# A graph layer over 100,000 nodes on one core: prologue and last stage reordered

**Trace summary.** How to read it: one execution, slowest core, us unless ns; L and a number is a source line. 1 busy time by engine, 2 the same in 40 slices (tenths; PEclk the granted TensorE clock), 3 DMA queues, 4 the chain that set the end, 5 groups by cost and what they waited for, 6 DMA issues and landing times. The chain is left out here.

```text
span 965.6 us, 13488 instructions
## 1 busy us (share of the span) xinstructions
PE 812.4 (84%) x3801; PEld 503.8 (52%) x3801; DVE 862.2 (89%) x1746; ACT 773.8 (80%) x1602; POOL 632.3 (65%) x604
## 2 busy tenths in 40 slices
PE   1177889899999998998999998998999999999871
PEld 0034555555555555655655655655655555555550
DVE  4859799999999999999999999999999999999851
ACT  1178698889889889889889889889888988989930
POOL 5777136777767767776777777776777777762134
PEclk9999899999999999999999999999999999999996
DMA  4343432532542533543444444344354254252211
GB/s 134 76 143 94 157 111 82 185 123 83 188 124 85 188 125 100 174 125 117 158 124 134 142 138 142 121 157 142 103 181 131 88 189 126 86 189 86 98 60 36
DMA packets 45911, 121.74 MB, mean 126 GB/s; under 512 B 14738, under 2 KB 17752, under 8 KB 39694
## 3 DMA queue, kind: packets, MB, share of 16 engines
q1 hardware_dynamic: 27022, 102.82, 30.8%
q0 software_dynamic: 18816, 18.07, 8.2%
HBM read 82.23 MB, written 39.85 MB: 126 GB/s over the span
## 5 line engine op out<-in xcount | busy, mean ns | idle before, releaser
L439 POOL DMA_INDIRECT XG<-in_x,GIDX x392 | 405.1, 1033 | 200.8 <-issue 113.4
L1155 PE MATMUL GATE<-HT,DW 128*128 128x512 f32 x784 | 373.7, 614 | 30.1 <-ACT HT L940 25.7
L444 POOL DMA_INDIRECT out<-RES,FIRST_SIDX x196 | 223.1, 1138 | 114.3 <-issue 59.2
L940 ACT ACTIVATE XN<-X,SHIFT,RSTD 128x64 f32<-128x64 f32 x784 | 270.2, 434 | 0.6
L1155 PEld LDWEIGHTS GATE<-HT,DW 128*128 128x128 f32 x784 | 140.0, 194 | 189.3 <-issue 98.4
L940 ACT ACTIVATE NN<-U,DB 128x512 f32<-128x512 f32 x98 | 70.8, 722 | 80.7 <-DVE U L595 80.7
L1216 PE MATMUL EP<-SW,HOT 128*128 128x256 f32 x392 | 100.6, 379 | 0.0
L545 DVE BATCH_NORM_STATS2 STATS<-X 128x6 f32<-128x128 f32 x392 | 86.0, 286 | 8.9 <-DMA X<-in_x 8.9
L586 DVE SCALAR_TENSOR_TENSOR T<-GATE,DB,SR 128x512 f32<-128x512 f32 x98 | 73.1, 746 | 22.9 <-ACT SR L940 22.9
L1216 PEld LDWEIGHTS EP<-SW,HOT 128*128 128x128 f32 x392 | 74.8, 191 | 13.4
L1164 PEld LDWEIGHTS TOUT<-ID,ZH 128*128 128x128 f32 x392 | 45.1, 141 | 61.9 <-issue 57.1
(11 more groups left out here) (169 smaller groups left out, 1329.5 us busy)
## 6 DMA issues: line engine op xcount, KB each, us to landing
SEG<-seg_rows SPq DMA_DIRECT2D x25, 1536.0 KB, 6.8
X<-in_x SPq DMA_DIRECT2D x24, 1024.0 KB, 7.6
out<-OUT SPq DMA_DIRECT2D x24, 1024.0 KB, 5.1
parked<-RES SPq DMA_DIRECT2D x25, 256.0 KB
XG<-in_x,GIDX POOLq DMA_INDIRECT x392
out<-RES,FIRST_SIDX POOLq DMA_INDIRECT x196
ATT<-attr_rows SPq DMA_DIRECT2D x75, 30.0 KB
attr_rows<-X SPq DMA_DIRECT2D x1, 750.0 KB
```

The source lines that it names most:

```text
L439: pool.indirect_dma_start(XG[b.slot][:, t, w, :], None, x, bass.IndirectOffsetOnAxis(GIDX[:, at:at + 1], 0)).then_inc(gathered[b.slot], 16)
L444: pool.indirect_dma_start(out, bass.IndirectOffsetOnAxis(index[:, at + t:at + t + 1], 0), results[:, t, :], None, bounds_check=bound, oob_ ...
L940: return act.activation(out_, in_, func, **kw)
L1155: mm(GATE[:, g, :], DW[:, g, :], HT[c % 2][:, :], start=True, stop=True).then_inc(q["gates_done"], 1)
```

**Timings so far.**

- median of 3 runs: 967.31 us (965.35 to 968.4)
- the profiled execution, its time / its span: 967.29 us / 965.6 us
- VectorE (DVE) busy: 862.2 us, 89%
- TensorE (PE) busy: 812.4 us, 84%
- ScalarE (ACT) busy: 773.8 us, 80%
- GpSimd (POOL) busy: 632.3 us, 65%
- mean granted clock of TensorE: 0.984

**Computes.**

```python
h = maximum(layernorm(x), 0)
m = h @ weight
ew = edge_attr[:, 3:4]
ea = (edge_attr[:, :3] @ W_e + b_e) * ew
e = concat([m[dst] * ew, m[src] * ew, ea]) @ W_pre + b_pre
mean, mn, mx, std = segment statistics of e over dst       # 0 where a node has no edge, std sqrt(1e-5)
agg = concat([mean, mn, mx, std])
o = concat([m, agg, agg * amp, agg * amp * att]) @ W_post + b_post   # amp, att: from log(degree + 1)
r, z, n = the gates of a GRU with input o and state h
out = x + (1 - z) * n + z * h
```

**Patch.**

- The inputs come on two queues (SyncE's and ScalarE's), the weights ahead of the first block's rows, which are loaded in two halves. Separate semaphores for each kind of load take the place of one for all.
- The preparation is cut into functions and spread: constants are zeroed on VectorE, weight copies go to ScalarE, and the bias parts, the scatter rows and the cast of the block keys go to GpSimd, behind the gathers of the first two blocks. Its products lie in other accumulators, and the 9 small loads of the message weights become one.
- Block 0 has no stage of its own any more: its rows, its edges' first half and the beginning of block 1 are interleaved with the making of the edge tables.
- The last stage has an order of its own. The GRU of block 23's edges, block 24's rows and block 24's edges run interleaved; block 24's edge path uses the accumulators `TOUT` and `GATE`, which its two chunks leave free. The scatters of block 23 no longer wait for the last dense store.

The core of the diff:

```diff
-        SETUP_LOADS = 16 * len(loads)
+        weights = [(CHP, by_channel), (ROWP[:, ALL_TILES:ROW_COLS], by_row[:, ALL_TILES:ROW_COLS]), ]
+        WEIGHT_LOADS = 16 * (len(weights) + 2)
         block = ctx.enter_context(nc.Block())
 
         def spread(ap, n):
@@ -303,40 +310,24 @@
         @block.sync
         def _(sp):
             sp.dma_start(GIDX[:, :], gidx).then_inc(q["index_loaded"], 16)
-            sp.dma_start(X[0][:, :, :], rows(x, 0)).then_inc(x_loaded[0], 16)
+            for to, of in weights:
+                sp.dma_start(to, of).then_inc(q["weights_loaded"], 16)
+            head = slice(0, GROUPS // 2)
+            tail = slice(GROUPS // 2, GROUPS)
+            sp.dma_start(X[0][:, head, :], rows(x, 0)[:, head, :]).then_inc(q["x_head"], 16)
+            sp.dma_start(X[0][:, tail, :], rows(x, 0)[:, tail, :]).then_inc(x_loaded[0], 16)
             sp.dma_start(ID[:, :], ident).then_inc(q["ident_loaded"], 16)
-            for to, of in loads:
-                sp.dma_start(to, of).then_inc(q["setup_loaded"], 16)
+            sp.dma_start(EW, by_row[:, 0:ALL_TILES]).then_inc(q["attr_loaded"], 16)
+            sp.dma_start(KB, key_b).then_inc(q["key_b_loaded"], 16)
 
             sp.wait_ge(q["flags_made"], 1)
-            sp.dma_start(wau_rows, WAUP[:, :, :]).then_inc(q["split_saved"], 16)
-            sp.wait_ge(q["flags_made"], 2)
-            sp.dma_start(bias_rows, BPART[:, :, :]).then_inc(q["split_saved"], 16)
-            sp.wait_ge(q["split_saved"], 32)
-            sp.wait_ge(q["zeroed"], 1)
-            n = 0
-            for j in range(PARTS):
-                for i in range(PARTS):
...
-            sp.wait_ge(q["flags_made"], 3)
-            sp.dma_start(seg_rows[0:2, :, :].rearrange("k p c -> p k c"), SEG_A).then_inc(q["split_saved"], 16)
-
-            sp.wait_ge(q["flags_made"], 4)
+            sp.dma_start(seg_rows[0:2, :, :].rearrange("k p c -> p k c"), SEG_A).then_inc(q["seg_saved"], 16)
+            sp.wait_ge(q["wau_split"], 1)
+            for i in range(PARTS):
+                sp.dma_start(wau_rows[:, i, :, :].rearrange("j r c -> r j c"), WAUP[:, :, :]).then_inc(q["wau_saved"], 16)
+            sp.wait_ge(q["counts_made"], 1)
+            sp.dma_start(seg_rows[2, :, :], SEG_I).then_inc(q["seg_saved"], 16)
             sp.dma_start(cnt_rows, CNT_R[:, :]).then_inc(q["cnt_saved"], 16)
-            sp.dma_start(seg_rows[2, :, :], SEG_I).then_inc(q["split_saved"], 16)
-            sp.wait_ge(q["cnt_saved"], 16)
-            counts = cnt_rows.rearrange("p c -> (p c)").rearrange("(a t p) -> t a p", a=2, p=P)
...
@@ -387,10 +378,27 @@
                 else:
                     sp.dma_start(rows(out, LAST_START, LAST_GROUPS), OUT[:, 0:LAST_GROUPS, :]).then_inc(stored[i.par], 16)
 
+            sp.wait_ge(q["seg_saved"], 32)
+            load_segments(At(None, 0))
+            sp.wait_ge(q["wau_saved"], 16 * PARTS)
+            sp.wait_ge(q["zeroed"], 1)
+            sp.dma_start(WAUG[0:PARTS * PARTS * AR, :], wau_rows.rearrange("j i r c -> (j i r) c")).then_inc(q["wau_loaded"], 16)
+            sp.wait_ge(q["attr_split"], 1)
+            sp.dma_start(attr_rows.rearrange("k p c -> p k c"), APART[:, :, :, :].rearrange("p i k c -> p (i k) c"))\
+                .then_inc(q["attr_saved"], 16)
+            sp.wait_ge(q["cnt_saved"], 16)
+            counts = cnt_rows.rearrange("p c -> (p c)").rearrange("(a t p) -> t a p", a=2, p=P)
+            sp.dma_start(CNT_T[:, :, :], counts).then_inc(q["cnt_loaded"], 16)
+            sp.wait_ge(q["att_zeroed"], 1)
+            sp.wait_ge(q["attr_saved"], 16)
             load_attributes(At(None, 0))
-            load_segments(At(None, 0))
             load_next(At(None, 0))
             load_segments(At(None, 1))
+            sp.wait_ge(q["bias_split"], 1)
+            sp.dma_start(bias_rows, BPART[:, :, :]).then_inc(q["bias_saved"], 16)
+            sp.wait_ge(q["bias_saved"], 16)
+            for a in range(2):
+                sp.dma_start(SBIAS[0:PARTS, a, :], bias_rows[0, :, :]).then_inc(q["bias_loaded"], 16)
             step(At(None, 0), more=False)
...
@@ -408,17 +416,10 @@
 
         @block.gpsimd
         def _(pool):
+            pool.memset(EPSC[:, :], EPS)
+            pool.memset(ONE[:, :], 1.0).then_inc(q["ones_made"], 1)
             pool.memset(ATT[0][:, :], 0.0)
-            pool.memset(ATT[1][:, :], 0.0)
-            pool.memset(WAUG[:, :], 0.0)
-            pool.memset(SBIAS[:, :, :], 0.0)
-            pool.memset(ONESB[:, :], 1.0)
-            pool.memset(DW[:, :, :], 0.0)
-            pool.memset(SW[:, :], 0.0)
...
@@ -447,7 +448,7 @@
 
             def scatter(b, final=False, tiles=TILES):
                 pool.wait_ge(q["res_done"], b.times(1, 1))
-                pool.wait_ge(q["blocks_final"], BLOCKS if final else b.times(1, 2))
+                pool.wait_ge(q["blocks_final"], min(b.off + 2, BLOCKS - 1) if not final else BLOCKS)
                 rows_to_out(FIRST_SIDX, TILES * b.off, RES[b.par], scattered[b.par], tiles)
...
+            def post_weights():
+                pool.wait_ge(q["weights_loaded"], WEIGHT_LOADS)
+                for w in (OW1, OW2):
+                    last = pool.tensor_tensor(w[:, 0:C], w[:, 0:C], w[:, 2 * C:3 * C], ALU.add)
+                last.then_inc(q["post_added"], 1)
+
+            def bias_parts():
+
+                pool.wait_ge(q["act_prep"], 1)
+                pool.tensor_tensor(BROW[:, 0:2 * C], BIR[:, 0:2 * C], BHR[:, 0:2 * C], ALU.add)
+                pool.tensor_copy(BROW[:, 2 * C:3 * C], BHR[:, 2 * C:3 * C])
+                link(pool.tensor_tensor(BROW[:, 3 * C:4 * C], BIR[:, 2 * C:3 * C], BPOST[:, 2 * C:3 * C], ALU.add))
+                link(pool.tensor_tensor(BROW[:, 0:2 * C], BROW[:, 0:2 * C], BPOST[:, 0:2 * C], ALU.add))
+                for i in range(PARTS):
+                    link(pool.tensor_copy(BPART[:, i, :], BROW[:, :] if i == 0 else BRES[:, :]))
+                    if i < PARTS - 1:
+                        link(pool.tensor_tensor(BRES[:, :], BROW[:, :] if i == 0 else BRES[:, :], BPART[:, i, :], ALU.subtract))
+                pool.sem_inc(q["bias_split"], 1)
+
+            def scatter_rows():
+
+                pool.wait_ge(q["keys_loaded"], 16)
+                pool.tensor_copy(KLF[:, :], KL[:, :])
+                link(pool.tensor_copy(W1[:, :], NL[:, :]))
+                link(pool.tensor_tensor(W1[:, :], KLF[:, :], W1[:, :], ALU.subtract))
+                link(pool.tensor_scalar(W1[:, :], W1[:, :], 0.0, float(OUT_OF_RANGE), ALU.is_equal, ALU.mult))
+                link(pool.tensor_tensor(W1[:, :], W1[:, :], KLF[:, :], ALU.add))
+                pool.tensor_copy(SIDX[:, :], W1[:, :]).then_inc(q["sidx_made"], 1)
+
+            def block_keys():
+
+                pool.wait_ge(q["key_b_loaded"], 16)
+                pool.tensor_copy(KBF, KB).then_inc(q["keys_cast"], 1)
+
             first = At(None, 0)
             gather(first, 0)
             gather(first, 1)
             gather(first.next(), 0)
             gather(first.next(), 1)
+            post_weights()
+            bias_parts()
+            scatter_rows()
+            block_keys()
             for k in range(BLOCKS):
                 step(At(None, k))
             before_last, last = At(None, BLOCKS - 2), At(None, BLOCKS - 1)
-            scatter(before_last, final=True)
+            scatter(before_last)
             scatter(last, final=True, tiles=LAST_TILES)
             any_late = pool.value_load(LATE[0:1, BLOCKS:BLOCKS + 1], min_val=0, max_val=1)
...
+            b0, b1 = At(None, 0), At(None, 1)
+            zeros()
+            no_edges()
+            row_stats(b0, 0)
+            message_root()
+            row_stats(b0, 1)
+            bias_vector()
+            row_stats(b0, 2)
+            row_stats(b0, 3)
+            gate_weights()
+            flags()
+            first_rstd()
+            shifts(b0)
+            run_starts()
+            attr_products()
+            carries()
+            attr_part(0)
+            attr_rest(0)
+            counts()
+            wau_parts()
+            reset_n(b0, 0)
+            input_n(b0, 0)
+            attr_part(1)
+            attr_rest(1)
+            after("attr")
+            copy(APART[:, 2, :, :], AE[:, :, :]).then_inc(q["attr_split"], 1)
+            keep_old(b0, 0)
+            take_new(b0, 0)
+            reset_n(b0, 1)
+            input_n(b0, 1)
             edge_stats(b0)
+            keep_old(b0, 1)
...
+            add_x(b0, 0)
+            reset_n(b0, 2)
+            input_n(b0, 2)
+            first_edge_rstd()
             weights(b0)
             weighted(b0)
...
+            keep_h(b0)
+            keep_old(b0, 2)
+            take_new(b0, 2)
+            add_x(b0, 1)
+            for c in range(CHUNKS):
+                row_stats(b1, c)
+            reset_n(b0, 3)
+            input_n(b0, 3)
+            keep_old(b0, 3)
+            edge_stats(b1)
+            take_new(b0, 3)
+            scan(b0, 0)
+            rstd(b1)
```

(261 more changed lines are left out.)

396 lines of the change are left out of this document (174 added, 222 removed).

**After the run.** The edit saved 2.5% of the run time.

The changed kernel takes 942.96 us (median of 4 runs, 941.92 to 943.71) against 967.86 us of the kernel before: a ratio of 0.9747 (95% interval 0.9726 to 0.9767), so it is 2.5% faster. The profiled execution's span fell from 965.6 to 942.0 us, by 23.6 us. VectorE is busy for 91% of it (89% before).

The account below looks back on a forecast made before the run. Between the rewritten stages VectorE sets the pace (busy 89%), and the scatter queue bounds the finish. 967.3 less 17 us at block 1's stage and 3.5 us at the end gave 947 us, range 937 to 957.

Parts of the forecast that it names:

- a gain of 17 us until block 1's stage begins: Prologue: block 1's stage, begun at 93.39 us before, was put at 76 us, a gain of 17 us.
- 3.5 us behind the last stage's start: Kernel end: block 23's results come earlier after the last stage's start, 25 us instead of 28.5, gaining 3.5 us.
- The first row arithmetic, forecast near 27 us: Prologue: row scaling at 17 to 20 us and VectorE's first row arithmetic near 27, against 55.82 before.
- "another" 7.19 us: Old kernel's prologue: VectorE waits 7.19 us, until 55.82, for the first row arithmetic, read as following the 6.59 us gates.
- 40 us or more of work on VectorE: Between first row arithmetic and block 1's stage: VectorE has an estimated 40 us or more of table and block work.
- The gates were priced too high: Block 0: gates at 6.59 us for each of four chunks, in turn with ScalarE's turns and table loads.
- The step that the messages wait for attributes coming back from DRAM: Block 0: messages wait for attributes that go out to DRAM and back; no separate size given.
- That not all of it would be kept: From first row arithmetic to block 1's stage: only part of the 28 us gain is kept, leaving 17 us.
- The strongest counter-case: Prologue: interleaved queues stall and GpSimd's chores delay block 2's gathers; stage 1 near 100 us, time about 971; slower 0.04.
- The end came out as forecast: Kernel end: the scatter queue binds the finish, so an earlier last block gains only what block 23's results gain, 3.5 us.

**Why the prediction was right, and where it was off.**

**The direction and the size held, by the predicted path.** 947 us with a range of 937 to 957 was forecast, 942.96 us was measured. The forecast was a gain of 17 us until block 1's stage begins and of 3.5 us behind the last stage's start. Measured: 21.8 us and 3.9 us, less 2.0 us lost between the two (2.5 lost in block 1's stage, 0.5 won back after it) and 0.1 at the end. The forecast took the gain at block 1's stage to last to the end. In the profiled execution that gain was 4.8 us larger than forecast, and the 2.0 us lost behind it brought the sum nearer to the measured time: that is luck.

**The main cause.** Until block 1's stage begins the kernel is paced by short chains between in-order engines, and the change keeps VectorE supplied during them: that stage starts at 71.61 instead of 93.39 us. VectorE has 14.0 us less idle time and 7.8 us less work in that stretch. Three parts of the change carry it. With block 0's row scaling put behind the edge tables again, stage 2 (the first row arithmetic of block 2, at 108.54 us in the changed kernel and at 127.83 before) came 7.6 us later and the kernel took 952.13 us, because VectorE then waited 9.33 us for the first rows to come through ScalarE and TensorE. With all loads on one queue, in the old order and behind one semaphore, it came 5.7 us later (948.36 us). With GpSimd's chores put back on VectorE it came 1.9 us later (945.71 us), the least of the three and near the spread between executions. All three together put it 17.1 us later, of the 19.3 us by which the change had moved it, and the kernel took 960.83 us. With only the last stage put back to its old order the kernel took 946.95 us instead of 942.96.

**The first row arithmetic, forecast near 27 us, came at 27.72.** This step was right: the weights are there at 7.9 us, the row statistics and gate weights follow, and row scaling starts at 17.32 us. One reading of the kernel before was not: the forecast has VectorE wait "another" 7.19 us behind the 6.59 us of the first gates. The two run at the same time (the wait from 48.63 to 55.82 us, the gates from 51.19 to 57.78).

**Too much was then written off in block 0.** The forecast put 49 us between the first row arithmetic and block 1's stage (27 to 76): 40 us or more of work on VectorE, and some 9 us for waits. It took 43.9 us. The work was sized well, at 38.5 us; the waits were mis-sized, at 5.4 us (7.7 us in the run with the same prologue and only the last stage put back):

```profile
27.72:71.61 43.89, 24.97 (x94) 14.14 (x94) 38.50 (x79) 34.89 (x65) 36.08 (x42) 0.83 0.47 143
```

The gates were priced too high, at the 6.59 us of the first chunk before for each of four chunks, 26.4 us in all. Of the four only the first was slow. They took 5.10, then 2.84 and 1.12, then 3.70, then 2.84 and 1.13 us, 16.7 us together. How much of the difference in VectorE's waits that makes was not measured. The step that the messages wait for attributes coming back from DRAM did not occur either. The attribute loads were issued at 39.8 us, and when TensorE came to the messages at 47.87 us it did not stand still for them.

**Part of the gain is lost again.** That not all of it would be kept was forecast. From 28.1 us at the first row arithmetic, 21.8 are left at stage 1 and 19.3 at stage 2. The 6.3 us lost before stage 1 are more work for VectorE in this stretch, part of what it did ahead of the first row arithmetic before. In the kernel before it was busy there for 32.1 us and idle for 5.5, in the changed one for 38.5 and 5.4, while its work ahead of the first row arithmetic fell from 31.9 to 17.6 us:

```profile
55.82:93.39 37.57, 30.08 (x111) 15.24 (x110) 32.10 (x66) 30.28 (x62) 29.46 (x27) 0.95 0.36 114
```

ScalarE is nearly as full towards the end of the stretch. From the evacuation of the messages at 52.04 to the end of block 1's first gate at 70.90 it is busy 16.0 of 18.9 us, with three table loads among it; the prologue has nine table loads up to stage 1 where it had six, 11.5 us for 7.7. Here is its line in the changed kernel:

```profile
62.67 2.76 ACT L1058 ACTIVATE XN<-X,SHIFT,RSTD 128x64 f32<-128x64 f32 x8
65.45 1.05 ACT L1058 ACTIVATE MST<-MST 64x1024 f32<-64x1024 f32 x1
66.52 1.28 ACT L1058 ACT_TABLE_LOAD   x1
67.82 0.46 ACT L1058 ACTIVATE NG<-W,ONE 128x200 f32<-128x200 f32 x1
68.30 0.60 ACT L1058 ACTIVATE HT<-TIN 128x512 f32<-128x512 f32 x1
68.92 1.28 ACT L1058 ACT_TABLE_LOAD   x1
70.21 0.69 ACT L1058 ACTIVATE SR<-GATE,DB 128x512 f32<-128x512 f32 x1
```

The first `HT` of block 1 is copied only after all that stands ahead of it, and the gates follow. A run in which TensorE was released 8 us earlier there left this copy at 68.61 us and the time at 942.65 us, so it is not TensorE's pause that sets it. In this execution ScalarE's stream did not delay the start of stage 1: VectorE worked right up to it and had waited 2.6 us in all since 52.04 us, half of that for ScalarE. In four of the other runs VectorE did wait there, 0.9 to 1.3 us, for the first gate.

What a table load costs is told by the Trainium skill too (page "ScalarE: Activation LUTs", section "What ACT_TABLE_LOAD costs"): about 1.28 us and about 1.38 us of drain with each. The trace agrees with the first, not with the second: the root ends at 66.50, the load begins at 66.52, and the logarithm begins at 67.82, so a switch costs 1.3 us here.

In block 1's stage (36.9 us, 34.4 before) VectorE has as much work as before (28.5 and 28.4 us) and more idle time. It waits for gathered rows, for ScalarE and for the gates:

```profile
DVE STATS L571 <- DMA XG<-in_x,GIDX: 3.0, 1, 3.0
DVE ZN L658 <- ACT NN L1058: 1.4, 1, 1.4
DVE S L685 <- ACT H L1058: 1.2, 1, 1.2
DVE U L642 <- PE GATE L1358: 0.8, 1, 0.8
```

The 2.5 us lost in this stage belong to this execution and not surely to the kernel. In the run with the same prologue and only the last stage put back, block 1's stage began at 73.95 us and took 34.2 us, as long as before, and stage 2 began at 108.19 us. So the gain at stage 2 is firm (19.3 and 19.6 us), and how the loss ahead of it is split is not.

**The strongest counter-case did not come true.** It was that finely interleaved streams stall on each other and that GpSimd's chores hold back block 2's gathers, for a stage 1 near 100 us. The chores did hold GpSimd for 10.4 us (47.8 to 58.2), and in the profiled execution VectorE waited 3.0 us for gathered rows. But that wait lies inside stage 1 (85.6 to 88.6 us), and the four profiled runs that leave the chores on GpSimd and change one other thing do not have it. In these VectorE waited 1.3 to 2.6 us there for block 2's own rows, as in the kernel before (2.7 us). With the chores on VectorE stage 2 came 1.9 us later, so on GpSimd they cost less than they save.

**The end came out as forecast.** The gain lies in when block 23's results stand: scatters began 24.6 us after the last stage's start where 25 was estimated, and from the first scatter to the end the kernel takes 24.5 us, as before (24.4).

**What to carry to other kernels.**

A prologue is its own stage with its own limit: price it by when the first full-rate stage begins, not by shares of the span, and see which engine stands idle in which wait. Put work that nobody awaits (tables, splits) into the time in which the first rows travel through the other engines, and order the loads by their first use, each behind its own semaphore, so that no user waits for a load that it does not need (with the second queue this was worth 5.7 us here). When one engine's waits are filled, expect its moved work to take back part of the gain (6.3 of 28.1 us here), and look at the other in-order streams before releasing one of them: ahead of block 1's first gates it was ScalarE's that was full, and releasing TensorE gained nothing.

**What the runs showed of the hardware.**

A group of four gates took 5.40 us at 68.95 us and 3.70 us at 79.68 us, in the same kernel. TensorE had stood still for 13.18 us shortly before the former. Its granted clock around these (columns as above; the stretches are the pause, the slow gates with what precedes them, what follows to the next gates, and those):

```profile
50.20:63.40 13.20, 0.05 (x1) 0.00 (x0) 12.97 (x22) 9.29 (x20) 11.65 (x15) 0.62 0.08 21
63.40:74.40 11.00, 8.58 (x24) 5.23 (x25) 7.42 (x14) 7.40 (x14) 8.56 (x9) 0.69 0.44 148
74.40:79.60 5.20, 3.68 (x18) 1.84 (x16) 1.98 (x4) 4.43 (x9) 3.93 (x5) 1.00 0.65 227
79.60:84.00 4.40, 4.15 (x12) 1.89 (x13) 4.40 (x5) 4.34 (x12) 3.23 (x4) 1.00 0.18 13
```

Over the 5.40 us of the slow gates alone the granted clock is 0.68 on average, over the 3.70 us 1.00. As 5.40 x 0.68 is 3.7, the clock accounts for the difference.

In the run with the third sum with x moved ahead of the first scan the clock stood at 0.50, the lower level of 1.2 GHz, from 55.4 to 69.2 us, although TensorE did 3.4 us of work in it. The Trainium skill (page "TensorE: Matmul & The Clock Gate", section "What's actually happening") tells of the same two levels, the lower one after idle time. The trace agrees for these gates. The first gates of the prologue are slow as well (6.59 us before, 5.10 us after), but the granted clock of those stretches reads 1.00, so by that record the clock does not account for them, and their cause stays open.

The same chores cost unequal amounts on the two engines: a two-operation scalar instruction on 128x200 took 1.71 us on GpSimd and 0.26 on VectorE, while a sum of that shape took 0.60 and 0.44 us.
